# One load queue with a place for each group of x, sums on VectorE, and U's and V's products over four column quarters

### What is the reference?

```python
x = x + attn(layernorm(x))            # x: 16 x 2048 x 1024
x = x + ffn(layernorm(x))

def attn(x):                          # one head; the softmax runs over the axis of heads (size 1),
    v = x @ w_v.T                     # so every weight is 1 and each row gets the sum of all values
    return sum_over_rows(v) @ w_o.T   # one row of 1024 for each sequence

def absmean(W):                       # ternary weights: -1, 0, 1
    gamma = mean(abs(W)) + 1e-6
    return sign(W) * minimum(round(abs(W / gamma)), 1.0)

def ffn(x):                           # W_fc: 4096 x 1024, W_proj: 1024 x 4096
    h = gelu(layernorm(x, w=1, b=0) @ absmean(W_fc).T)
    h = layernorm(h, ln_w, ln_b)
    return h @ absmean(W_proj).T
```

### What was edited?

All loads of the first stage go out on SyncE's queue: each of the 16 groups of x has a place of its own (12 of them where WV and LT lie later), WV is loaded over them as they are used up, then WO and W_fc. GpSimd's sums move to VectorE. The scans of |W| take pairs of tiles: 2048 elements an instruction, W_proj's all on ScalarE, W_fc's split between ScalarE and VectorE. The quantizing of W_fc takes pairs of tiles in the first block. U's and V's products go to four column quarters of PE by j modulo 4, and the four partial results are added by the selecting product that follows.

```diff
-K_V = 11
-K_ABS = 6
+K_V = (0, 8, 10, 12, 14)
+K_ABS = 8
+        XS = [at(f"XS{n}", [128, D], F32, wv_at + 4096 * n) for n in range(8)]
+        XS += [at(f"XS{8 + n}", [128, D], F32, lt_at + 4096 * n) for n in range(4)] + XR
 # SyncE
             for n in range(16):
-                if n >= 4:
-                    sync.wait_ge(p_sv, n - 3)
-                sync.dma_start(out=XR[n % 4][:], in_=xg[XO[n], :, :]).then_inc(d_ring[n % 4], 16)
+                if n < 12:
+                    sync.dma_start(out=XS[n][:], in_=xg[XO[n], :, :]).then_inc(d_x[n], 16)
+                else:
+                    sync.dma_start(out=XS[n][:], in_=xg[XO[n], :, :]).then_inc(d_ring[n - 12], 16)
+            for k in range(4):
+                sync.wait_ge(p_sv, 2 * k + 2)
+                sync.dma_start(out=WV[:, 2 * k:2 * k + 2, :],
+                               in_=wvg[2 * k:2 * k + 2].rearrange("c p d -> p c d")).then_inc(d_wv[k], 16)
             for k in range(4):
                 WO, h = (WO0, k) if k < 2 else (WO1, k - 2)
+                if k < 2:
+                    sync.wait_ge(p_sv, 2 * k + 10)
 # GpSimd: the sums S1 += GT and S2 += GSQ of the first block (32 tiles) are gone
 # ScalarE
-                if 2 <= q < 6:
-                    scalar.dma_start(out=WV[:, 2 * (q - 2):2 * (q - 2) + 2, :], ...)
+                if k < 15:
+                    scalar.activation(out=PB[:].rearrange("p (j d) -> p j d", j=2), in_=WF[:, 2 * k:2 * k + 2, :],
+                                      func=AF.Abs, accum_out=pscan[:, k:k + 1]).then_inc(a_scf, 1)
-                    if b == 0 and j + LA < NJ:
-                        sign_f(j + LA)
+                    if b == 0 and j % 2 == 0 and j + LA < NJ:
+                        sign_f(j + LA, 2)
+                            scalar.activation(out=PB[:], in_=XR2[k % 2], func=AF.Abs,
+                                              accum_out=pscan[:, k:k + 1]).then_inc(a_scp, 1)
 # TensorE
                         for hh in range(2):
-                            last = tensor.matmul(out=F[2 + hh][0:6, :], lhsT=LW[:, j, :],
+                            q = 32 * (j % 4)
+                            last = tensor.matmul(out=F[2 + hh][q:q + 6, :], lhsT=LW[:, j, :],
                                                  rhs=QP[:, j, 512 * hh:512 * hh + 512],
-                                                 start=(j == 0), stop=(j == 31), skip_group_check=True)
+                                                 start=(j < 4), stop=(j >= 28), skip_group_check=True,
+                                                 tile_position=(0, q))
 # VectorE
+            abs_f(0)                      # between the last product with WO and the attention's row
-            for k in range(K_V, 16):      # one tile each
+            for k in K_V[1:]:             # a pair each
+                abs_f(k)
-                    if b == 0 and j + LA < NJ:
-                        quant_f(j + LA)
-                    if b >= 1:
-                        vector.wait_ge(a_sq, c + 1)
+                    if b == 0 and j % 2 == 0 and j + LA < NJ:
+                        quant_f(j + LA, 2)
+                    vector.wait_ge(a_sq, c + 1)
                     # ... S1 += GT, S2 += GSQ, now in every block
-                            vector.tensor_reduce(out=pscan[:, t:t + 1], in_=XR[(16 + t) % 4][:], axis=AX, op=OP.add,
-                                                 apply_absolute_value=True).then_inc(v_scp, 1)
```

More of the change, by code:

```diff
@@ L30, with scan_pairs @@
 SCAN0, SCAN1 = 1, 26
-def scan_tiles(j):
+def scan_pairs(j):
     if not SCAN0 <= j < SCAN1:
@@ L34, in scan_tiles @@
     n = SCAN1 - SCAN0
-    return list(range(32 * (j - SCAN0) // n, 32 * (j - SCAN0 + 1) // n))
-def scan_on_act(t):
-    return t % 2 == 1
+    return list(range(16 * (j - SCAN0) // n, 16 * (j - SCAN0 + 1) // n))
 J_GP = 27
@@ L93, in build_nc @@
         WV = at("WV", [128, 8, D], F32, wv_at)
-        wo_at = top[0]
+        lt_at = top[0]
         LT = new("LT", [128, 2, 8, 512], F16, 16384)
-        WO0 = at("WO0", [128, 4, D], F32, wo_at)
-        XR = [new(f"XR{k}", [128, D], F32, 4096) for k in range(4)]
+        WO0 = at("WO0", [128, 4, D], F32, lt_at)
+        XRT = new("XR", [128, 4, D], F32, 16384)
+        XR = [XRT[:, k, :] for k in range(4)]
+        XR2 = [XRT[:, 2 * k:2 * k + 2, :].rearrange("p k d -> p (k d)") for k in range(2)]
+        XS = [at(f"XS{n}", [128, D], F32, wv_at + 4096 * n) for n in range(8)]
+        XS += [at(f"XS{8 + n}", [128, D], F32, lt_at + 4096 * n) for n in range(4)] + XR
         ATT0 = new("ATT0", [128, D], F32, 4096)
@@ L140, in build_nc @@
         d_ring = [sem(f"d_ring{k}") for k in range(4)]
+        d_x = [sem(f"d_x{k}") for k in range(12)]
         d_wv = [sem(f"d_wv{k}") for k in range(4)]
@@ L150, in build_nc @@
         v_gf = sem("v_gf"); v_tf = sem("v_tf"); v_qf = sem("v_qf")
-        v_scp = sem("v_scp"); v_gp = sem("v_gp"); v_tp = sem("v_tp"); v_qp = sem("v_qp")
+        v_gp = sem("v_gp"); v_tp = sem("v_tp"); v_qp = sem("v_qp")
         v_hi = sem("v_hi"); v_s2 = sem("v_s2"); v_g = sem("v_g"); v_ev = sem("v_ev"); v_i16 = sem("v_i16")
@@ L160, in build_nc @@
         a_ev = sem("a_ev")
-        g_s1 = sem("g_s1"); g_s2 = sem("g_s2")
         p_tr = sem("p_tr"); p_mx = sem("p_mx"); p_sv = sem("p_sv"); p_vb = sem("p_vb"); p_ab = sem("p_ab")
@@ L173, in build_nc @@
                 ring += [("wa", n) for n in range(16)]
-        at_ring = {what: 80 + m for m, what in enumerate(ring)}
+        at_ring = {what: 68 + m for m, what in enumerate(ring)}
         def landed(r):
@@ L212, in transposes @@
                                              in_=HL(gr)[:, s, :]).then_inc(d_tr[gr % 2], 16)
-            def scanned(q):
-                sync.wait_ge(a_scp if scan_on_act(q) else v_scp, q // 2 + 1)
             for t in range(32):
@@ L220, in _ @@
                 else:
-                    scanned(t - 4)
-                r = 16 + t
+                    sync.wait_ge(a_scp, (t - 4) // 2 + 1)
+                r = 4 + t
                 sync.dma_start(out=XR[r % 4][:], in_=wpg[t, :, :]).then_inc(d_ring[r % 4], 16)
@@ L225, in _ @@
                 if u < 4:
-                    scanned(28 + u)
+                    sync.wait_ge(a_scp, 15 + u // 2)
                 else:
                     sync.wait_ge(v_qp, u - 3)
-                r = 48 + u
+                r = 36 + u
                 sync.dma_start(out=XR[r % 4][:], in_=wpg[u, :, :]).then_inc(d_ring[r % 4], 16)
@@ L244, in load @@
                     src = wvg[n, :, :] if n < 8 else wog[n - 8, :, :]
-                r = 80 + m
+                r = 68 + m
                 sync.dma_start(out=XR[r % 4][:], in_=src).then_inc(d_ring[r % 4], 16)
@@ L262, in _ @@
         def _(gpsimd):
[L264 to L276, removed]
             gpsimd.wait_ge(v_qf, 32)
@@ L297, in _, with sign_f @@
         def _(scalar):
-            def sign_f(j):
+            def sign_f(j, n=1):
                 if j == 0:
                     scalar.wait_ge(v_tf, 1)
-                scalar.activation(out=QF[:, j, :], in_=WF[:, j, :], func=AF.Sign, saturate=False,
-                                  bias=tf).then_inc(a_sf, 1)
+                scalar.activation(out=QF[:, j:j + n, :], in_=WF[:, j:j + n, :], func=AF.Sign, saturate=False,
+                                  bias=tf).then_inc(a_sf, n)
             def sign_p(u):
-                s, v = landed(48 + u)
+                s, v = landed(36 + u)
                 scalar.wait_ge(s, v)
@@ L308, in sign_p @@
                     scalar.wait_ge(v_tp, 1)
-                scalar.activation(out=QP[:, u, :], in_=XR[(48 + u) % 4][:], func=AF.Sign, saturate=False,
+                scalar.activation(out=QP[:, u, :], in_=XR[(36 + u) % 4][:], func=AF.Sign, saturate=False,
                                   bias=tp).then_inc(a_sp, 1)
@@ L327, in abs_f @@
             def abs_f(k):
+                if k in K_V:
+                    return
+                n = k - sum(v < k for v in K_V)
                 scalar.wait_ge(d_wf[k], 16)
[L329 to L336, removed]
+                if n >= 1:
+                    scalar.wait_ge(a_scf, n)
+                if k < 15:
+                    scalar.activation(out=PB[:].rearrange("p (j d) -> p j d", j=2), in_=WF[:, 2 * k:2 * k + 2, :],
+                                      func=AF.Abs, accum_out=pscan[:, k:k + 1]).then_inc(a_scf, 1)
+                else:
+                    scalar.activation(out=P[0], in_=WF[:, 31, :], func=AF.Abs,
+                                      accum_out=pscan[:, 16:17]).then_inc(a_scf, 1)
             def hi_0(g):
@@ L341, in hi_0 @@
                     scalar.wait_ge(p_tr, 4 * (g - 2) + 4)
-                scalar.activation(out=HL(g)[:, 0, :], in_=XR[XO.index(g) % 4][:], func=AF.Copy).then_inc(a_hi, 1)
+                scalar.activation(out=HL(g)[:, 0, :], in_=XR[g][:], func=AF.Copy).then_inc(a_hi, 1)
             def evict_hi(g):
@@ L356, in _ @@
```

(93 more changed lines are left out.)

### Where does the old version spend its time?

How to read it: one execution, slowest core, us unless ns; L and a number is a source line. 1 busy time by engine, 2 the same in 40 slices (tenths; PEclk the granted TensorE clock), 3 DMA queues, 4 the chain that set the end, 5 groups by cost and what they waited for, 6 DMA issues and landing times.

```text
span 2003.3 us, 23819 instructions; the slowest of 8 cores (1990.5 to 2003.3 us)
## 1 busy us (share of the span) xinstructions
PE 1877.0 (94%) x8626; PEld 862.8 (43%) x8626; DVE 1139.3 (57%) x1662; ACT 511.5 (26%) x763; POOL 138.9 (7%) x133
## 2 busy tenths in 40 slices
PE   4429879999999999999999999999999999999998
PEld 2213334444444444444444444444444444444443
DVE  4579996557767677537740677137730676147421
ACT  0266655113322332013310332013210332023200
POOL 0006670000000000000000000000000000000000
PEclk8759989999999999999999999999999999999999
DMA  5962438520054002610041003210040003100010
GB/s 177 322 216 100 153 104 283 139 85 1 0 147 161 29 1 55 239 43 1 0 113 35 22 1 63 72 35 1 1 127 30 13 1 64 43 22 1 0 43 21
DMA packets 93556, 148.44 MB, mean 74 GB/s; under 512 B 63104, under 2 KB 63232, under 8 KB 91392
## 3 DMA queue, kind: packets, MB, share of 16 engines
q1 hardware_dynamic: 83120, 109.17, 18.2%
q0 software_dynamic: 9232, 33.56, 4.7%
q10 hardware_dynamic: 1088, 4.19, 0.7%
HBM read 115.44 MB, written 16.78 MB: 66 GB/s over the span
## 4 chain that ended last, share of the span: by engine, by line
PE 88%; DVE 5%; issue 3%; DMA 1%; DVEq 1%; ACT 1%; POOL 0%; SPq 0%; ACTq 0%; POOLq 0%
PE FB L527 40%; PE PB L604 39%; PE PB L548 3%; DVE G L895 2%; PE PB L573 1%; PE FB L548 1%; PE FB L468 1%; DMA XR<-x 1%; DVE small L903 1%; PE FB L452 1%; DVE G L881 1%; PE FB L564 1%; PE FB L442 1%; ACT GT L389 0%; POOL S L276 0%
## 5 line engine op out<-in xcount | busy, mean ns | idle before, releaser
L527 PE MATMUL FB<-LT,QF 128*128 128x512 f16 x4096 | 896.1, 382 | 19.4 <-DVE QF L695 19.2
L604 PE MATMUL PB<-QP,G 128*128 128x512 fp8e4 x3584 | 776.1, 379 | 0.0
L527 PEld LDWEIGHTS FB<-LT,QF 128*128 128x128 fp8e4 x4096 | 402.0, 98 | 511.6 <-issue 36.3
L604 PEld LDWEIGHTS PB<-QP,G 128*128 128x128 f16 x3584 | 350.5, 98 | 421.6 <-issue 0.6
L389 ACT ACTIVATE GT<-FB 128x512 f32<-128x512 f32 x256 | 152.7, 597 | 997.8 <-PE FB L527 532.8
L881 DVE TENSOR_SCALAR G<-GT,lnw_c 128x512 f16<-128x512 f32 x256 | 135.2, 528 | 194.9 <-ACT GT L389 194.8
L755 DVE SCALAR_TENSOR_TENSOR XE<-PB,small,XE 128x1024 f32<-128x1024 f32 x28 | 35.9, 1284 | 347.9 <-PE PB L604 346.4
L895 DVE SCALAR_TENSOR_TENSOR G<-GT,lnw_c,G 128x512 f16<-128x512 f32 x256 | 211.4, 826 | 0.4
L892 DVE TENSOR_TENSOR S<-S,GT 128x512 f32<-128x512 f32 x217 | 150.2, 692 | 51.9 <-ACT GSQ L396 51.9
L396 ACT ACTIVATE GSQ<-GT 128x512 f32<-128x512 f32 x256 | 161.2, 630 | 29.0 <-POOL S L276 5.5
L893 DVE TENSOR_TENSOR S<-S,GSQ 128x512 f32<-128x512 f32 x217 | 148.5, 684 | 0.0
(11 more groups left out here) (134 smaller groups left out, 756.5 us busy)
## 6 DMA issues: line engine op xcount, KB each, us to landing
XR<-wp SPq DMA_DIRECT2D x64, 512.0 KB, 4.4
XR<-x SPq DMA_DIRECT2D x60, 512.0 KB, 5.3
WF<-wf SPq DMA_DIRECT2D x16, 1024.0 KB, 29.8
XE<-x POOLq DMA_DIRECT2D x32, 512.0 KB, 3.8
out<-XE POOLq DMA_DIRECT2D x31, 512.0 KB, 2.9
WV<-wv ACTq DMA_DIRECT2D x4, 1024.0 KB, 6.6
WO<-wo SPq DMA_DIRECT2D x4, 1024.0 KB, 13.1
XR<-wv SPq DMA_DIRECT2D x8, 512.0 KB, 7.0
```

What stands on the lines that cost most here:

```text
L527: last = tensor.matmul(out=F[j % 4], lhsT=QF[:, j, 128 * d:128 * d + 128], rhs=LT[:, s, d, :], start=(d == 0 and s == 0), stop=(d == 7 and ...
L604: last = tensor.matmul(out=P[tg % 2][:, 512 * hh:512 * hh + 512], lhsT=G[:, j, s, 128 * tg:128 * tg + 128], rhs=QP[:, j, 512 * hh:512 * hh ...
```

### How long did it take before?

| what | value |
|---|---|
| median of 3 runs | 2001.81 us (2001.27 to 2004.2) |
| profiled execution, its own time | 2004.88 us |
| its span on the slowest core | 2003.3 us (all cores 1990.5 to 2003.3) |
| TensorE (PE) busy | 1877.0 us, 94% |
| VectorE (DVE) busy | 1139.3 us, 57% |
| ScalarE (ACT) busy | 511.5 us, 26% |
| GpSimd (POOL) busy | 138.9 us, 7% |
| first fc product starts | 147.53 us |

### What was predicted before the run?

The prediction took x's loads to bound the first stage and VectorE beside GpSimd to pace the first block, with no difference after 430 us, where TensorE is busy. Sum: 2002 - 26 - 20 - 6 = 1950 us, range 1932 to 1968.

### Did it help?

Change in run time: -2.6%.

The changed kernel takes 1950.59 us (median of 4 runs, 1948.1 to 1950.74), the kernel before 2002.07 us (1 run more than in the table above, 2001.27 to 2004.2): a ratio of 0.9738, 95% interval 0.9721 to 0.9755, or 51.5 us less. In some executions the cores of one die run at a lower clock and the time is longer; the times given here leave those out. The profiled execution after took 1948.1 us, with a span of 1946.6 us on its slowest core (all cores 1940.9 to 1946.6).

A forecast was written before the change was run, and what follows sets the result against it.

The forecast's parts named there:

- The first stage saves 26 us: Start to first fc product: with a place for every group, loads run ahead; 147.5 us becomes near 121, about 26 saved.
- A group costs 2.3 us, so the products end near 51 us: Products of x: 2.3 us for each of 16 groups, ending near 51 us instead of 74.
- VectorE paces the first block's tiles at 4.7 us because GpSimd holds it up, and without GpSimd a tile takes 4.1 us even with the two sums on top: First block's tiles of hidden units: about 4.7 us each becomes 3.75, or about 4.1 with waits, on VectorE.
- The saving of 15 us: First block: 26 tiles, faster without GpSimd's sums, save 15 us together.
- The wait for GpSimd at the end is worth 5 us: End of the first block: the wait for GpSimd goes, some 5 us; with the tiles' 15 us, 20 us.
- U's and V's products overlap by half, which saves 6 us: U's and V's 64 products, 13.90 us on the path: overlap of about half, 6 us saved.
- The prediction's doubt: U's and V's products: two follow each other in one quarter, so only about half overlap was expected.

### Why was the prediction right, and where its steps were not?

The time was forecast at 1950 us (1932 to 1968), and 1950.59 us was measured against 2002.07 us before. The main cause is the first stage. With a place for each group of x, and x, WV, WO and W_fc on one queue, the products of x end at 48.2 us instead of 73.6 us, and on the mean of the eight cores the first fc product starts 26.8 us earlier, half of the 52.8 us by which the spans shrank. With the places and the queue both put back the kernel took 1973.69 us, 23.1 us more. The second cause is GpSimd: with the first block's sums alone put back on it the kernel took 1961.61 us, 11.0 us more.

1. *The first stage saves 26 us.* The first fc product moved from 147.53 to 118.06 us on the profiled cores, 29.5 us; the mean of the eight cores moved from 144.2 to 117.5 us, 26.8 us. The size was right. The reason given was only part of it: that each place is reloaded only after its product. With four places but all loads on one queue the products of x ended at 62.4 us. With four places and WV's loads on a second queue they ended at 70.4 us. So 8.0 us of the waits for x came from WV's transfers on the second queue, which share the DMA engines with the x tiles that TensorE is waiting for, and 14.2 us from the places (7.0 and 15.7 us on the mean of the eight cores). Nor did the prediction see that the places pay twice. With four places and one queue the first fc product waited for the last tiles of W_fc, which landed at 133 us: the DMA engines had moved 168 GB/s from 25 to 50 us and never made that up. With a place for each group they ran at 335 GB/s in that stretch, and W_fc was never waited for at the end.

2. *A group costs 2.3 us, so the products end near 51 us.* They ended at 48.2 us: two groups at 3.75 and 2.72 us, then 14 at 1.82 us. Fed without gaps, TensorE stayed at 2.4 GHz; before, with a granted clock of 0.80 from 25 to 50 us, it paid 2.85 to 3.75 us for the group after each wait of 5 to 10 us for an x tile.

3. *VectorE paces the first block's tiles at 4.7 us because GpSimd holds it up, and without GpSimd a tile takes 4.1 us even with the two sums on top.* The first block's fc products went from 146.8 to 130.0 us, 4.06 us a tile, and VectorE's work for a tile is 3.77 us where 3.75 was forecast. The saving of 15 us was counted for 26 tiles, those of the window that was read; the block has 32, at 4.59 us before, so the gain of 0.6 us a tile was put too high (it was 0.53), the number of tiles too low, and 16.8 us came of it. The reason was shown from both sides: with the sums moved to VectorE as the only change to the kernel before, the kernel was 17 us faster (ratio 0.9915) although VectorE did 1.37 us more of its own a tile; with the sums alone put back on GpSimd in the changed kernel, VectorE's three lines (the quantizing of a pair, the second half of G and the first) went from 2345, 744 and 483 ns to 3152, 1496 and 1265 ns. The Trainium skill's page "GPSIMD Engine Reference", section "Key points", says that GpSimd shares its interfaces to SBUF with VectorE, and that instructions with two SBUF inputs or in a two-port mode contend with it. The trace agrees for the two-input lines (744 to 1496 ns); the scan, with one input, took 1206 ns beside GpSimd and 1214 ns without it. The first half of G has one tensor input too and was held up all the same (483 to 1265 ns): by that sentence it would have to run in a two-port mode, which no run here shows.

4. *The wait for GpSimd at the end is worth 5 us.* The stretch of the sums and of the projection of three groups went from 89.6 to 85.5 us on the profiled cores, 4.1 us, and back to 89.5 us with the sums on GpSimd; on the mean of the eight cores it was 1.9 us. The wait itself is the smaller part: it went from 1.24 to 0.57 us. The rest is TensorE's clock, which the step left out: the projection's next eight products cost 3.58 us before and 1.89 us after, at a granted clock of 0.86 and 1.00 around them. Which of TensorE's pauses let the clock fall there was not tried.

5. *U's and V's products overlap by half, which saves 6 us.* This step was wrong, and two errors cancelled. Four quarters overlapped almost fully: 13.97 us in one quarter and 3.63 us in four, a factor of 3.85. The section "Theoretical Speedup" of the Trainium skill's page "TensorEngine Tiling (Array Packing)" gives up to 4 for 32 columns or fewer, and the trace comes close. The prediction's doubt, that two products in a row in one quarter hold back the next quarter, does not show. But TensorE then waits 2.75 us for VectorE, which was hidden under the long products before: VectorE is still finishing the next block's layer norm when the first projected bank is to be emptied; it waits 4.86 us there for ScalarE, and ScalarE 6.04 us for the transposing transfers into LT. The 16 products after that wait cost 5.30 us, where they cost 3.63 us with nothing to wait for. So 7.5 us of 13.9 were saved in the stretch and 6.6 us at the start of the second block. That this is near the 6 us forecast is luck of the slowest core: on the mean of the eight cores it was 8.6 us.

Put back one at a time on the changed kernel, the places and the queue (23.1 us), the sums (11.0 us) and the quarters (4.2 us) come to 38.3 of 51.5 us. Beside these runs the kernel before took 2003.8 to 2004.4 us, and 2002.07 us beside the change, so each of these differences is good to some 2 us. Taken alone on the kernel before, the sums gave 17 us and not 11, so the parts do not simply add. The rest is the scan in pairs with its new split, and what it does together with the sums: without GpSimd's sums the old scan still left the first block's fc products at 134.0 us, 4.0 us above the changed kernel. The scan's part was not run alone, and its size stays open.

### What carries over to other kernels?

When an engine waits for loads, look at what else is on the DMA engines in that moment as well as at the free buffers: a second queue with data that is needed later can cost the tile that is needed now. Then follow the loads to the last one that the next stage needs, because a faster front alone only moves the wait there. Work handed to GpSimd was not free for VectorE here: compare VectorE's own lines in stretches with and without GpSimd before calling it an offload.

### What did the runs show of the hardware?

- VectorE's instructions of the three lines beside GpSimd's adds have nearly always one of two lengths: 0.47 or 1.50 us, 0.75 or 1.75 us, and in the kernel before 1.27 or 2.29 us for the quantizing of one tile. Each is held up by 0.8 to 1.0 us or not at all; at most two of a line's instructions in the first block lie between. The scan, at 1.21 us each time, was never held up.
- GpSimd's adds of 128 x 512 f32 take 1.27 to 3.40 us each from 155 to 230 us in the experiment with the sums back on it, against 683 ns on VectorE.
- Products in different column quarters overlapped although two in a row went to the same quarter: 64 products in 3.63 us, against 13.97 us in one quarter.
- With all eight cores loading, the DMA engines of a core, busy for the whole of a stretch, moved 330 to 345 GB/s (50 to 100 us of the changed kernel).
